# Nine destination blocks of a graph network gathered as 146 contiguous edge tiles, the other forty multiplied in five strips of 1024

**Profiler page.** The page is one execution under the profiler, slowest core; times in us unless marked ns, Lnnn a source line. Parts: engine busy times, 40 slices in busy tenths (PEclk is TensorE's granted clock), DMA queues, the critical chain, the costliest instruction groups (busy, mean ns, idle before and its releaser), DMA issues. The chain is left out here.

```text
span 3240.8 us, 44117 instructions
## 1 busy us (share of the span) xinstructions
PE 2943.5 (91%) x18657; PEld 1740.9 (54%) x18657; DVE 1047.2 (32%) x1860; ACT 729.8 (23%) x1173; POOL 1114.7 (34%) x1012
## 2 busy tenths in 40 slices
PE   1799969997899869999999999999899877999998
PEld 1688835553444335555555555554355664555554
DVE  5899922223200261211111111113311483222122
ACT  4799912223100230000000000001100383011000
POOL 5000013330000004562562663664167101553564
PEclk6899979998999979999999999999899987999999
DMA  7133599994466226666665665664566213665665
GB/s 260 50 129 129 163 244 173 164 170 89 120 147 146 44 66 206 178 171 169 177 175 165 182 178 163 173 173 121 146 181 179 78 54 101 176 180 161 171 170 156
DMA packets 768367, 492.61 MB, mean 152 GB/s; under 512 B 362500, under 2 KB 749836, under 8 KB 767568
## 3 DMA queue, kind: packets, MB, share of 16 engines
q1 hardware_dynamic: 705362, 395.76, 50.5%
q0 software_dynamic: 30112, 62.69, 6.6%
q10 hardware_dynamic: 32702, 31.44, 3.1%
HBM read 334.89 MB, written 76.82 MB: 127 GB/s over the span
## 5 line engine op out<-in xcount | busy, mean ns | idle before, releaser
L2159 PE MATMUL acc<-tbuf,hs 128*128 128x448 fp8e4 x8232 | 1602.0, 354 | 20.0 <-PEq L1242 8.8
L2136 POOL DMA_INDIRECT grow<-hrows,glist x882 | 940.6, 1066 | 791.9 <-PE acc L2183 388.3
L2159 PEld LDWEIGHTS acc<-tbuf,hs 128*128 128x128 f16 x8232 | 801.2, 98 | 762.9 <-issue 52.5
L2298 DVE TENSOR_TENSOR edge_loc<-iota,gdl 128x768 f16<-128x768 bf16 x147 | 140.6, 971 | 743.9 <-PE acc L2183 714.4
L731 PE MATMUL quad<-K,S 128*128 128x196 bf16 x1568 | 278.0, 250 | 17.6 <-DVE K L655 17.6
L1627 PE MATMUL acc<-tbuf,hs 128*128 128x512 fp8e4 (+1 forms) x1300 | 279.6, 369 | 14.9 <-DMA tbuf<-table 14.9
L711 ACT ACTIVATE stage<-quad 128x784 fp8e4<-128x784 f32 x392 | 287.4, 838 | 11.6 <-PE quad L731 5.8
L735 PE MATMUL deg<-K,S 128*128 128x196 bf16 x1568 | 276.8, 248 | 0.0
L1500 PE MATMUL acc<-tbuf,hs 128*128 128x512 fp8e4 (+1 forms) x1300 | 267.4, 369 | 0.7 <-issue 0.7
L2267 ACT ACTIVATE H<-B,vectors 128x448 f32<-128x448 f32 (+2 forms) x56 | 37.4, 668 | 820.3 <-DVE B L2338 820.3
L1500 PEld LDWEIGHTS acc<-tbuf,hs 128*128 128x128 f16 x1300 | 123.6, 98 | 144.4 <-issue 4.3
(11 more groups left out here) (301 smaller groups left out, 2008.5 us busy)
## 6 DMA issues: line engine op xcount, KB each, us to landing
tbuf<-table SPq DMA_DIRECT2D x294, 448.0 KB, 3.6
tbuf<-table SPq DMA_DIRECT2D x294, 336.0 KB, 3.2
table<-stage SPq DMA_DIRECT2D x6, 5488.0 KB, 19.4
grow<-hrows,glist POOLq DMA_INDIRECT x882
hrows<-hs SPq DMA_DIRECT2D x28, 448.0 KB, 4.4
feat<-in_edge_attr_dram ACTq DMA_DIRECT2D x27, 448.0 KB, 6.6
C<-factors ACTq DMA_DIRECT2D x2, 3136.0 KB, 12.5
table<-stage SPq DMA_DIRECT2D x2, 2744.0 KB, 12.2
```

Source lines behind the costliest of these rows:

```text
L2136: g.indirect_dma_start(out=grow[:, n % 2, t, :], out_offset=None, in_=k.hrows[l % 2], in_offset=bass.IndirectOffsetOnAxis(k.glist[:, i // ...
L2159: mm = T.matmul(acc(s, h), rows[l % 2][:, g * US + r, part, :], counts[:, (r - lo) * STRIP + h * HALF:(r - lo) * STRIP + (h + 1) * HALF], ...
L2298: V.tensor_tensor(hot[:, n % 2, :, :], k.iota[:, 0:P].unsqueeze(1).to_broadcast([P, GH, P]), k.gdl[:, i // GU, i % GU * GH:(i % GU + 1) * ...
```

**Starting point.**

| | before |
|---|---|
| time, median of three runs | 3236.9 us |
| span of the profiled execution | 3240.8 us |
| TensorE busy with matmuls | 2943.5 us (91%) |
| TensorE loading weights | 1740.9 us (54%) |
| VectorE busy | 1047.2 us (32%) |
| ScalarE busy | 729.8 us (23%) |
| GpSimd busy | 1114.7 us (34%) |
| HBM read, written | 334.89 MB, 76.82 MB |

**Computes.**

```python
N, E, D = 6250, 100000, 128
src = randint(E, 0, N); dst = randint(E, 0, N)
o = argsort(dst, stable=True); src, dst = src[o], dst[o]

h = relu(layernorm(x)); x = x + gcn(h, src, dst)            # 2 layers, batch norms
h = relu(layernorm(x)); x = x + sage(h, src, dst)           # 4 layers
h = relu(layernorm(x)); x = x + message_net(h, edges, edge_attr)
h = relu(layernorm(x)); x = x + conv(h, edges)              # 2 layers, elu

def sage_layer(h, src, dst, Ws, Wn, b):
    deg = segment_sum(ones, dst, N)
    agg = segment_sum(h[src], dst, N) / maximum(deg, 1)
    return h @ Ws + agg @ Wn + b

def gcn_conv(h, W, b):                                      # conv
    return segment_sum((dinv[s] * dinv[d]) * (h @ W)[s], d, N) + b
```

**Patch.** Now 40 destination blocks are dense, in 5 strips of 1024 columns (2 halves of 512), and 9 are gathered. The last 146 x 128 edges of the sorted list are cut into 146 tiles without regard to blocks; each tile has a one-hot of 72 columns whose window of destinations moves by 8 from tile to tile. The sums of the 9 blocks lie in three groups of 3 blocks, one accumulator each, which a matmul of zeros opens; a tile whose window crosses from one group to the next is multiplied in two pieces. Units are still 6 tiles, now 25 in a layer, one every 2.25 dense pieces from the 12th piece of the layer on. Both halves of a strip are turned in one accumulator, one after the other, and the last strip's rows are stored from ScalarE's queue. In the first stage VectorE tests that every edge lies in its tile's window; if not, the kernel takes another path. The lists of the gathered edges are read straight from `src` and `dst`, and the steps that found the starts of the blocks go.

```diff
-GB0 = (NU - 1) * US
-GT = 18
-GU = 3
-GH = GT // GU
-GCAP = GT * P
-NGH = GU * US
+DENSE = 5
+DSTRIP = 1024
+DHALF = DSTRIP // 2
+DSU = DSTRIP // 2
+GB0 = DENSE * DSTRIP // P
+GBASE = GB0 * P
+GBANK = 3
+NGB = (NS - GB0) // GBANK
+GT = 146
+GH = 6
+NGH = -(-GT // GH)
+GW = 72
+GSTEP = 8
+GEDGE0 = E - GT * P
+GDST0 = N - GSTEP * GT - (GW - GSTEP) // 2
+GROWS = GT // 2
+assert P * N == GSTEP * E and NGB * GBANK == NS - GB0 and GROWS * 2 == GT
...
+                sp.dma_start(tail[:, :, :], dst[GEDGE0:E].rearrange("(q a p) -> q a p", a=2, p=P)
+                             ).then_inc(tail_got.h, 16)
...
+                dve.wait_ge(tail_got.h, tail_got.at(16))
+                for a in range(2):
+                    ins = V.tensor_scalar(tail_at[:, a, :], tail[:, a, :], tail0[:, a:a + 1], None, ALU.subtract)
+                link(ins)
+                flat_at = tail_at[:, :, :].rearrange("q a p -> q (a p)")
+                flat_tail = tail[:, :, :].rearrange("q a p -> q (a p)")
+                link(V.scalar_tensor_tensor(tail_in[:, :], flat_at, -float(GW - 1), flat_at, ALU.add, ALU.mult))
+                link(V.tensor_scalar(tail_in[:, :], tail_in[:, :], 0.5, None, ALU.is_lt))
+                V.scalar_tensor_tensor(tail_in[:, :], flat_tail, GBASE - 0.5, tail_in[:, :], ALU.is_gt, ALU.mult,
+                                       accum_out=seen[0:GROWS, 4:5]).then_inc(seen_ok.h, 1)
+                V.scalar_tensor_tensor(junk[:, 0:7, :].rearrange("p g e -> p (g e)")[:, 0:COLS], di[:, :], GBASE - 0.5,
+                                       ones[:, 0:1].to_broadcast([P, COLS]), ALU.is_lt, ALU.mult,
+                                       accum_out=seen[:, 3:4]).then_inc(seen_ok.h, 1)
+                dve.wait_ge(seen_ok.h, seen_ok.at(2))
...
-                dve.wait_ge(g_step.h, g_step.at(1))
-                V.tensor_copy(blocks[:, :].rearrange("p (i m) -> p i m", m=4),
-                              pair[2][:, 0:4 * NWG].rearrange("p (m i) -> p i m", m=4)[:, NWG - 3:NWG, :]
-                              ).then_inc(g_step.h, 1)
-                dve.wait_ge(g_step.h, g_step.at(2))
-                mine, after = (blocks[:, GB0 % 4 + i:GB0 % 4 + i + US] for i in range(2))
-                V.tensor_tensor(excess[:, :], after, mine, ALU.subtract).then_inc(g_step.h, 1)
-                dve.wait_ge(g_step.h, g_step.at(3))
-                V.tensor_reduce(k.spilled[:, 1:2], excess[:, :], AX, ALU.max).then_inc(g_step.h, 1)
-                dve.wait_ge(g_step.h, g_step.at(4))
-                V.tensor_scalar(k.spilled[:, 1:2], k.spilled[:, 1:2], GCAP + 0.5, None, ALU.is_gt).then_inc(g_step.h, 1)
-                dve.wait_ge(g_step.h, g_step.at(5))
-                V.tensor_tensor(k.spilled[:, 0:1], k.spilled[:, 0:1], k.spilled[:, 1:2], ALU.max).then_inc(g_step.h, 1)
-                V.tensor_scalar(excess[:, :], mine, lane[:, 0:1], float(E), ALU.add, ALU.min).then_inc(g_step.h, 1)
-                dve.wait_ge(g_step.h, g_step.at(7))
-                V.tensor_scalar(k.gof[:, :], excess[:, :], 2.0, None, ALU.mult)
...
         if lists:
-            @block.gpsimd
-            def _(pool):
-                last = pool.to_reg(2 * E)
+            @block.sync
+            def _(sp):
                 got = k.sem("g_lists", fresh=True)
-                flat = k.edge_pairs.rearrange("(a b) t -> a (b t)", b=P)
-                for n in range(US):
-                    nc.gpsimd.indirect_dma_start(out=k.glist[:, n, :], out_offset=None, in_=flat,
-                                                 in_offset=bass.IndirectOffsetOnAxis(k.gof[:, n:n + 1], 1),
-                                                 bounds_check=last, oob_is_err=False).then_inc(got.h, 16)
+                for to, a in ((k.glist, src), (k.gdst, dst_list)):
+                    sp.dma_start(to, a[GEDGE0:E].rearrange("(t p) -> p t", p=P), allow_slow_non_contiguous=True
+                                 ).then_inc(got.h, 16)
...
-    at = slot * 4 * SU
-    sp.dma_start(tbuf[:, at:at + (hi - lo) * SU].rearrange("p (b u) -> p b u", u=SU),
-                 k.table[t * US + lo:t * US + hi, :, bass.ds(s * SU, SU)].rearrange("b l u -> l b u")
+    su = k.su
+    at = slot * 4 * su
+    sp.dma_start(tbuf[:, at:at + (hi - lo) * su].rearrange("p (b u) -> p b u", u=su),
+                 k.table[t * US + lo:t * US + hi, :, bass.ds(s * su, su)].rearrange("b l u -> l b u")
...
-DENSE = NU - 1
-LAST_S = NU - 1
-CHUNKS = [(0, 0), (0, 1), (1, 0), (1, 1), (2, 0), (2, 1), (LAST_S, 0), (3, 0), (3, 1), (4, 0), (4, 1), (LAST_S, 1),
-          (5, 0), (5, 1)]
-TURNS = [0, 1, 2, 3, 4, LAST_S, 5]
-TURN_AT, TURN_LAST_AT, OWN_AT = 2, 12, 12
-GATHER_AT = {at: n for n, at in enumerate(sorted([(s, i) for s in range(1, DENSE) for i in (1, 4, 7, 10)] + [(4, 13)]))}
+LAST_S = DENSE
+CHUNKS = [(0, 0), (0, 1), (1, 0), (1, 1), (LAST_S, 0), (2, 0), (2, 1), (LAST_S, 1), (3, 0), (3, 1), (LAST_S, 2),
+          (4, 0), (4, 1)]
+GROUP_IN = {2: 0, 3: 1, 4: 2}
+OWN_AT, GROUP_TURN_AT = 12, 12
+UNIT_AT = [11 + round(2.25 * n) for n in range(NGH)]
+GATHER_AT = {divmod(p, len(PIECES)): n for n, p in enumerate(UNIT_AT)}
+NROWS_OUT = DENSE + NGB
...
+def turn_at(l, s):
+
+    return (2, 3) if l == 0 or s else (1, 2)
...
+def tiles_of(i):
+
+    return range(i * GH, min((i + 1) * GH, GT))
+
+
+def groups_of(t):
+
+    lo, hi = max(GDST0 + GSTEP * t, GBASE), min(GDST0 + GSTEP * t + GW, NP)
+    spans = [(g, max(lo, first_col(LAST_S, g)), min(hi, first_col(LAST_S, g + 1))) for g in range(NGB)]
+    return [(g, a, b) for g, a, b in spans if a < b]
...
-    def turn_bank(q, n):
-
-        return k.bank[4 + q][:, 0:n * P]
-
-    def events(l, s):
-
-        first = (l, s - 1) if s else (l - 1, DENSE - 1)
-        return ([first] if first[0] >= 0 else []) + ([(l, LAST_S)] if s == DENSE - 1 else [])
+    def turn_bank(n):
+
+        return k.bank[4][:, 0:n * P]
...
-                g.memset(grow[:, :, :, :], 0.0).then_inc(g_set.h, 1)
-                pool.wait_ge(g_set.h, g_set.at(1))
-                pool.wait_ge(gdl_ok.h, gdl_ok.at(1))
+                if missing:
+                    g.iota(k.gstart, [[GSTEP, GT]], base=GDST0, channel_multiplier=0).then_inc(g_set.h, 1)
+                    pool.wait_ge(gdl_ok.h, gdl_ok.at(1))
                 for l in range(L):
-                    pool.wait_ge(hr_out.h, hr_out.at(16 * (len(ROW_STORES) + l * NU)))
+                    pool.wait_ge(hr_out.h, hr_out.at(16 * (len(ROW_STORES) + l * NROWS_OUT)))
                     for i in range(NGH):
                         n = l * NGH + i
                         if n >= 2:
                             pool.wait_ge(g_used.h, g_used.at(n - 1))
-                        for t in range(GH):
-                            at = 2 * (i % GU * GH + t)
-                            g.indirect_dma_start(out=grow[:, n % 2, t, :], out_offset=None, in_=k.hrows[l % 2],
-                                                 in_offset=bass.IndirectOffsetOnAxis(k.glist[:, i // GU, at:at + 1], 0),
+                        for t in tiles_of(i):
+                            g.indirect_dma_start(out=grow[:, n % 2, t - i * GH, :], out_offset=None, in_=k.hrows[l % 2],
+                                                 in_offset=bass.IndirectOffsetOnAxis(k.glist[:, t:t + 1], 0),
                                                  bounds_check=bound, oob_is_err=False).then_inc(g_got[n % 2].h, 16)
...
                         for r in range(lo, hi):
                             for part in range(2):
                                 mm = T.matmul(acc(s, h), rows[l % 2][:, g * US + r, part, :],
-                                              counts[:, (r - lo) * STRIP + h * HALF:(r - lo) * STRIP + (h + 1) * HALF],
+                                              counts[:, (r - lo) * DSTRIP + h * DHALF:(r - lo) * DSTRIP + (h + 1) * DHALF],
...
                 def gathered(l, i):
 
-                    n, b = l * NGH + i, i // GU
-                    q = 0 if b < HALVES[0][1] else 1
-                    to = acc(LAST_S, q)[:, (b - HALVES[q][0]) * P:(b - HALVES[q][0] + 1) * P]
-                    if i % GU == 0:
-                        if l and b == HALVES[q][0]:
-                            pe.wait_ge(acc_read.h, acc_read.at(count(l - 1, LAST_S, q)))
-                        if conv:
-                            T.matmul(to, own[l][:, :], v[:, (GB0 + b) * P:(GB0 + b + 1) * P], start=True, stop=False,
-                                     skip_group_check=True)
+                    n = l * NGH + i
+                    for g in range(NGB):
+                        if GFIRST[g] in tiles_of(i):
+                            if l:
+                                pe.wait_ge(acc_read.h, acc_read.at(count(l - 1, LAST_S, g)))
+                            if conv:
+                                T.matmul(acc(LAST_S, g), own[l][:, :], v[:, chunk_of(LAST_S, g)], start=True, stop=False,
+                                         skip_group_check=True)
+                            else:
```

(207 more changed lines are left out.)

139 lines of the change are left out of this document (65 added, 74 removed).

**Outcome.** Faster: a run takes 2.4% less time than it did.

The changed kernel takes 3157.7 us, the median of four runs (3151.7 to 3164.7), against 3236.8 us before: a ratio of 0.976, 95% interval 0.9742 to 0.9778. That is 79 us less, where 43 less were forecast.

A forecast was written before the change was run, and what follows sets the result against it. TensorE was taken to bound the seven layers that the change touches; -74 (dense) + 18 (gathered) + 10 (GpSimd) + 3 (early stages) = -43 us, so about 3194 us, range 3165 to 3232.

The forecast's parts named there:

- The dense part: Dense matmuls in the seven layers: 980 of 512 columns for 1176 of 448, 10.6 us less a layer, 74 in seven.
- the price of a gathered matmul: Gathered part: about 326 matmuls of 72 columns at 62 ns, 20 us instead of 17.5, so +18 us in seven layers.
- the new pace-maker: GpSimd's fetches: 8.4 us for a unit of six, wanted every 8.0 us; 1.5 us a layer added, 10 in all.
- The early stages: New test in the first stage and steps that go from the tables' stage: roughly cancel, +3 us.
- the slow case of 8.9 us a unit: Strongest way to the other side: GpSimd's fetch with landing at 8.9 us, 267 us a layer, about 3307 us; slower 0.11.

**Why the forecast was too small.**

The forecast was 3194 us (3165 to 3232): 74 us less of dense matmuls, 18 us more of gathered ones, 10 us of waiting for GpSimd and 3 us in the early stages. The measured time is 3157.7 us, beyond the range on the fast side. The main cause of the measured gain is that TensorE, which bounds the seven layers, has 76.2 us less of dense matmuls to do, and that the gathered matmuls, though they serve 9 blocks instead of 7, became 23.3 us cheaper as well, because their one-hots have 72 columns instead of 128: with 128 they were busy 22.1 us more than before, and the kernel took 3209.6 us.

**The dense part was right.** 980 matmuls of 512 columns for 1176 of 448 is the same time for each column: 74 us less was forecast, 76.2 were measured. With the narrow tiles in place and only the two blocks left in the dense part, in 6 strips of 896, the kernel took 3211.6 us, so that moving them is worth 54 us on balance: 81.3 us of dense matmuls less 24.1 us of gathered ones, and small changes.

**The step that failed is the price of a gathered matmul.** It was put at 62 ns, because the 1764 weight loads of these matmuls were busy for 110.9 us, 63 ns each, and that was read as the least that a matmul with its own load can take. In fact a row of 12 matmuls of 72 columns takes 0.38 us, from its start to that of the next group, so 32 ns each: the loads run under the matmuls before them and set no pace here. So the gathered line fell by 23.3 us instead of rising by 18. That is 41 us, about the whole gap of 40 us between the forecast's 43 and the profiled 82.9 us; the other terms that were off nearly cancel.

- With one-hots of 128 columns and all else of the change kept, a row of 12 took 0.67 us and the kernel 3209.6 us, 52 us more than the changed kernel. Were loads the limit, it would have been some 12 us.
- With every gathered matmul cut in two halves, twice the loads and the same columns, a matmul of 36 columns or fewer came every 25 ns, and the kernel took 3193.8 us, 36 us more. A pace of 63 ns would have cost 145 us.

The Trainium skill, page "TensorE: Matmul & The Clock Gate", section "Back-to-back issue gap", puts the gap of a single isolated matmul of N columns at N / 2.4 + 2.5 ns, with an issue floor of about 25 ns from 1 to 64 columns. By that, as an estimate, 72 columns take 32.5 ns and 128 take 56; the rows here, which are not isolated, came close to that: 25 ns (36 columns or fewer), 32 and 56 to 57 ns. For a sustained row of loads and matmuls of 128 columns the same section gives about 81 ns; here the trace shows 56 to 57, and the measurement decides.

**How the figure should have been read.** The sign was in the trace of before: a unit of 12 matmuls of 128 columns was followed by the next group after 0.68 us, 57 ns each, less than the 63 ns that each load was said to need. That busy time divided by the count says what one takes in a row of many, as was said of the page before, is not so for short rows: the 1764 matmuls had 122.5 us, 69 ns each, for a pace of 57, since the busy time holds the overlapping end of each row of 12. And for the loads, which follow the pace of the matmuls, it tells when they were active, not the least that they need.

**GpSimd** was feared as the new pace-maker, at 8.4 us for a unit that is wanted every 8.0 us, and 10 us were added. It did run almost without a rest, 116 fetches on end in a conv layer, but at 7.9 us a unit: the 8.4 us had been read off a unit whose first fetch, after a wait, took 0.6 us longer. TensorE waited only 5.0 us for gathered rows, and the slow case of 8.9 us a unit did not come.

**The early stages** were put at +3 us; the first of the seven layers began 1.6 us earlier. In the first stage VectorE does the new test while it waits for fetched rows: it ends the test at 30.8 us and still waits 3.6 us, where it waited 7.0 us before. It then goes on at 34.4 us against 31.9 before, since the rows come later; whether the load of the test's edges delays them is not shown.

**What the forecast did not see** are 5.0 us of matmuls of zeros, which open the gathered accumulators, and 8.2 us of TensorE's idle time: seven more waits at the opening of a strip, where a unit of gathered matmuls stands behind the last piece of the strip before. VectorE, in order, first builds the one-hots that this unit frees, and only then reads the accumulator that the next strip needs, 1.45 us too late. With these two units of each layer moved ahead by one piece all 14 waits went, and the kernel took 3140.5 us, 17 us less. The waits for gathered rows then rose from 5.0 to 11.5 us.

**What to carry to other kernels.**

Price a row of small matmuls by the distance from its start to the start of the group behind it, not by busy time or mean length, and never take the busy time of weight loads as their floor while matmuls cover them. A change in a line's busy time is not yet time won or lost when its rows are cut differently. When an engine runs its work in program order, look at what stands ahead of the instruction that frees the next stage's buffer: here one small unit at the end of a strip delayed the strip behind it. When a change takes columns off the engine that is the bottleneck, the gain is the columns by the measured time per column, less the new waits, so list those by the place of each new unit.

**What the runs showed of the hardware.**

A matmul with its own load of 128 x 128 f16 weights came every 25 ns where it had 36 columns or fewer (every gathered matmul cut in two), every 32 ns at 72 columns (the changed kernel) and every 56 to 57 ns at 128 (the kernel before, and the changed one with one-hots of 128 columns), all at a granted clock of 1.00 of full speed, the 2.4 GHz level, between 2720 and 3130 us. The weight loads themselves are listed with 98 to 99 ns each, up to four times the distance at which they follow each other. Indirect fetches of 128 rows were issued on end for 151 us, most of them 1.30 us apart, and TensorE waited for none of these rows.
